# GRU gates computed one Runge-Kutta stage ahead, in a fused GRU and coupled-oscillator kernel

## The chip, the cores and the metric

The kernel runs on the 8 cores of one Trainium2 chip, each with 8 of the 64 rows of the batch and all weights. Nothing is exchanged between cores. The metric is the device time of the slowest core in microseconds.

## The reference

The input x has 64 rows, 64 time steps and 512 features. First a GRU runs over time, then an oscillator network driven by its output:

```python
# GRU cell, per step
gi = x @ W_ih + b_ih;  gh = h @ W_hh + b_hh
r = sigmoid(i_r + h_r); z = sigmoid(i_z + h_z)
n = tanh(i_n + r * h_n)
h_new = (1.0 - z) * n + z * h
# x = x + (all h);  then per step, with drive = x[t]:
def _derivative(q, p, drive, coupling, bias):
    i_couple = jnp.tanh(q) @ coupling.T
    dq = q - q ** 3 / 3.0 - p + drive + i_couple + bias
    dp = EPSILON * (q + ALPHA - BETA * p)
# four derivatives (classical RK4, DT = 0.01), q and p clipped to +-20
# result: x + (all q)
```

So each of the 64 steps has four stages in a row, each with a tanh and a 512x512 product that needs the stage before, and one GRU step with a 512x1536 product that needs the GRU state before. The GRU of step u needs nothing of the oscillator.

## The kernel before

Features lie on the 128 partitions in K = 4 blocks, the 8 rows of the batch side by side, so a state vector is a 128x32 tile. Every fp32 product is made of fp16 parts: a value is split into a high part and a low part (the remainder), weights too, and a matmul with high weights moves 40 columns (zeros, high, low), one with low weights 32.

TensorE runs `step()` (line 407) once per time step t: `coupling()`, gate r, `coupling()`, gate n, `coupling()`, gate z, `coupling()`. A coupling (line 319) is 16 matmuls with low weights and 16 with high ones; it waits on the counter `th_parts`: 1 and 2 for the two halves of the high part of tanh, 3 and 4 for the low parts of these halves. The gates are those of step u = t + 1 (line 339), 32 matmuls each. In 36 of the 64 steps `project()` (line 366) follows the fourth coupling: eight matmuls that make one of the 12 pieces of x @ W_ih for the next chunk of 16 steps. The steps are run by loops (`Fori`) whose body is one step; there are seven of them, and the projecting ones have 12 passes.

The other engines have all 64 steps written out, in an order fixed by hand:

- VectorE writes the high part of tanh (`tanh_hi`, line 649) and the low part (`tanh_lo`, line 654) of each half, the cube and "rest" terms of a stage (`cube`, `stage_part`, `stage_rest`), sums the products (`stage_end`, line 689, one for each half), makes the terms of the next stages (`stage_given`), and evacuates gates: `gate_r_low` and `gate_r_sum` in stage 2, `gate_n_low` and `gate_n_hidden` in stage 3, `gate_n_reset` between its two sums, `gate_z_low` and `gate_z_sum` in stage 4, `new_h_part` (z_part) between and `new_h` behind that stage's sums. `hidden_lo` in stage 1 splits the new state for the gates. It also stores the pieces of the projection (`store_gi`) and splits x for later ones (`split_half_x_lo`), one half in stage 2, the other in stage 3, in 12 of the steps.
- ScalarE makes tanh of each half (line 469), the square, the gates' tanh (`gate_tanh`; sigmoid is made of tanh), and scalings (`times`).
- POOL does additions between tiles in SBUF: y, b and its sums, n_sum, h_minus_n.
- SyncE loads everything at the start and stores the output every four steps.

Stages are counted from 0 in the code; the text counts them 1 to 4.

Of the kernel before, what the change touches and what calls it, by code (L numbers as in the profile page):

```python
# [65 lines left out]
def gru_rk4_kernel(nc, x_in, cond_in, wih_in, whh_in, cpl_in, bih_in, bhh_in, bias_in, out):  # L66
# [21 lines left out]
    with ExitStack() as ctx:  # L88
# [60 lines left out]
        ps_gi = bank("ps_gi")  # L149
        ps_th = [bank("ps_th0"), bank("ps_th1")]  # L150

# [73 lines left out]
        def piece_of(t):  # L225
            chunk, m = divmod(t + M3 + 1, CHUNK)
            return [chunk * M3 + m] if m < M3 and chunk < CHUNKS else []

        def half_of(w, i):

            return w[:, i // 2, i % 2 * (N3 // 2):(i % 2 + 1) * (N3 // 2)]


        first_banks = [ps_th[0][:, :], ps_th[1][:, :], ps_gi[:, :]] + [ps_chain[:, i * 512:(i + 1) * 512] for i in (1, 0, 2)]

# [59 lines left out]
        def _(pe):  # L295
# [122 lines left out]
            for c in range(1, CHUNKS):  # L418
                first_piece = next(t for t in range(T) if piece_of(t) == [c * M3])
                with nc.tensor.Fori(at, first_piece):  # L420
                    step()
                with nc.tensor.Fori(0, M3) as m:
                    step()
                    project(c, m)
                at = first_piece + M3
            with nc.tensor.Fori(at, T - 1):
                step()
            for _ in range(4):
                coupling()

        @block.scalar
        def _(act):
# [36 lines left out]
            def tanh(t, s, a):  # L469
                i = 4 * t + s  # L470
                act.wait_ge(q_ready[a], i) if i else act.wait_ge(q_loaded, 2)
                nc.scalar.activation(ps_th[a][:, 0:HB], stage_input(s)[:, cols(a)], ACT.Tanh, scale=1 / UNIT).then_inc(th_ready[a], 1)  # L472

# [40 lines left out]
            for t in range(T):  # L514
                u = t + 1
                if t > 0:
                    stage_begins(t, 0)
                if u < T:
                    hidden_hi(u)
                    times(b_kept[:, :], b[:, :], B_KEPT, b_kept_ready)  # L520
# [11 lines left out]

                stage_begins(t, 1)
                act.wait_ge(y_ready[1], t + 1)
                times(y_kappa[:, 1, :], y[:, 1, :], KAPPA, y_kappa_ready[1])
                act.wait_ge(q_step_e_ready, t + 1)
                times(q_third[:, 0, :], q_step_e[:, :], 1.0 / 3, q_third_ready)
                if u < T:
                    gate_tanh(u, r_tanh, r_sum, r_sum_ready, r_ready, 0.5)
                for c, k in half_x_block_of(t):  # L540
                    scale_x(c, k)

                stage_begins(t, 2)
                if u < T:
                    times(b_term[:, 1, :], y[:, 1, :], B_Y1, b_term_ready[1])
                    times(b_term[:, 2, :], q[:, 2, :], B_Q2, b_term_ready[2])
                times(q_third[:, 1, :], q[:, 2, :], 2.0 / 3, q_third_ready)

                stage_begins(t, 3)
                if u < T:  # L550
                    gate_tanh(u, n_gate, n_sum, n_sum_ready, n_ready, 1.0)
                    new_b_drift(u)
                    gate_tanh(u, z_tanh, z_sum, z_sum_ready, z_ready, 0.5)
            act.wait_ge(clip_ready, T)
# [3 lines left out]
        def _(dve):  # L558
# [50 lines left out]
            def gate_r_low(u):  # L609
                if u % CHUNK == 0:  # L610
                    dve.wait_ge(gi_ready, (u // CHUNK + 1) * M3)
                gate_low(u, r_done, ps_rz, r_low, r_low_ready, gi[:, 0:K, u, :])
# [3 lines left out]

            def gate_z_low(u):
                gate_low(u, z_done, ps_rz if u else ps_gi, z_low, z_low_ready, gi[:, K:2 * K, u, :])

# [11 lines left out]
            def gate_n_reset(u):  # L631

                if u == 0:
                    dve.wait_ge(r_ready, 1)
                dve.wait_ge(n_hidden_ready, u + 1)
# [13 lines left out]
            def tanh_hi(t, s, a):  # L649
                dve.wait_ge(th_ready[a], 4 * t + s + 1)  # L650
                nc.vector.tensor_scalar(th16[:, blocks(a), TH_HI], by_block(ps_th[a][:, 0:HB]), TH_SCALE[s], None,  # L651
                                        op0=ALU.mult).then_inc(th_parts, 1)

            def tanh_lo(t, s, a):
                dve.wait_ge(th_parts, a + 1)
                fma(th16[:, blocks(a), TH_LO], by_block(ps_th[a][:, 0:HB]), TH_SCALE[s], th16[:, blocks(a), TH_HI], th_parts,
                    ALU.subtract)

# [83 lines left out]
            tanh_hi(0, 0, 1)  # L742
            tanh_lo(0, 0, 0)
            tanh_lo(0, 0, 1)
            def split_coupling(k):
# [20 lines left out]
            for t in range(T):  # L766
# [5 lines left out]
                if t > 0:  # L772
                    tanh_hi(t, 0, 1)
                    clip_q(t)
                    tanh_lo(t, 0, 0)
                    tanh_lo(t, 0, 1)
                own_e(t)
                cube(t)
                stage_rest(t, 0)
                if u < T:  # L780
                    hidden_lo(u)
                stage_end(t, 0, 0)
                stage_end(t, 0, 1)
                stage_given(t, 1)

                tanh_hi(t, 1, 0)
                tanh_hi(t, 1, 1)
                tanh_lo(t, 1, 0)
                tanh_lo(t, 1, 1)
                stage_part(t, 1)  # L790
                if u % CHUNK == 0:
                    for g in piece_of(t - 1):
                        store_gi(g)
                if u < T:
                    gate_r_low(u)
                stage_rest(t, 1)
                if u < T:
                    gate_r_sum(u)
                if u % CHUNK:
                    for g in piece_of(t - 1):  # L800
                        store_gi(g)
                for block_half in x_blocks_of(t, 0):
                    split_half_x_lo(*block_half)
# [6 lines left out]
                tanh_lo(t, 2, 0)  # L810
                tanh_lo(t, 2, 1)
                stage_part(t, 2)
                if u < T:
                    gate_n_low(u)
                stage_rest(t, 2)
                if u < T:
                    gate_n_hidden(u)
                for block_half in x_blocks_of(t, 1):
                    split_half_x_lo(*block_half)
                stage_end(t, 2, 0)  # L820
                if u < T:
                    gate_n_reset(u)
                stage_end(t, 2, 1)
                stage_given(t, 3)

# [3 lines left out]
                tanh_hi(t, 3, 1)  # L829
                tanh_lo(t, 3, 0)  # L830
                tanh_lo(t, 3, 1)
                stage_part(t, 3)
                if u < T:
                    gate_z_low(u)
                stage_rest(t, 3)
                if u < T:
                    gate_z_sum(u)
                stage_end(t, 3, 0)
                if u < T:
                    new_h_part(u)  # L840
                stage_end(t, 3, 1)
                if u < T:
                    new_h(u)
            clip_q(T)

        @block.gpsimd
        def _(pool):
# [50 lines left out]
            for t in range(T):  # L898
# [23 lines left out]
                stage_y(t, 2)  # L922
                if u < T:
                    sum_b(t, 1, b_sum[:, 0, :])
                    sum_b(t, 2, b_sum[:, 1, :])

                pool.wait_ge(q_third_ready, 2 * t + 2)
                add(q_sum[:, :], q_third[:, 0, :], q_third[:, 1, :], q_sum_ready)
                if u < T:
                    gate_n_sum(u)  # L930
                    pool.wait_ge(b_raw_ready, t + 1)
                    nc.gpsimd.tensor_scalar(b[:, :], b_raw[:, :], B_MIN * UNIT, B_MAX * UNIT, op0=ALU.max, op1=ALU.min).then_inc(b_ready, 1)
                    h_less_n(u)
                    drive_base(u)
# [41 lines left out]
```

## Time and profile before

| | |
|---|---|
| median of three runs | 471.94 us (470.07 to 472.1) |
| the profiled execution | 471.25 us |
| its span, slowest core (others 466.8 to 468.9) | 469.4 us |
| TensorE busy (matmul) | 414.9 us, 88% |
| VectorE busy | 414.8 us, 88% |
| ScalarE busy | 299.3 us, 64% |
| POOL busy | 292.2 us, 62% |
| TensorE's granted clock from about 50 us on | full |
| DMA | busy in the first 35 us, then nearly idle |

The span is first to last instruction. Matmuls are pipelined and their ends are modelled, so distances between starts say more than busy times. A row of the timeline names start, duration, engine, line of the code and operation, output and inputs; consecutive equal instructions are merged with their count, and a bracket gives the idle time before and what ended it.

### The profile page before, as it was taken

How to read it: one execution, taken by the hardware profiler on the slowest of the kernel's cores; microseconds unless marked ns; L12 is line 12 of the kernel's file. 1: busy time of each engine (PE TensorE's matmuls, PEld its weight loads, DVE VectorE, ACT ScalarE, POOL GpSimd, SP SyncE). 2: the span in 40 equal slices, each digit the busy share in tenths (PEclk: the TensorE clock that was granted, in tenths of full speed). 3: DMA queues.
4: the chain of work that ended last, by engine and by line, in shares of the span. 5: the costliest groups of instructions: out<-in, count | busy, mean ns of one | idle time of the engine just before them, and what ended most of it. 6: DMA issues, size and time to landing. Idle time of an engine off the chain costs nothing.

```text
span 469.4 us, 37440 instructions; the slowest of 8 cores (466.8 to 469.4 us)
## 1 busy us (share of the span) xinstructions
PE 414.9 (88%) x14720; PEld 399.5 (85%) x14720; DVE 414.8 (88%) x3274; ACT 299.3 (64%) x1759; POOL 292.2 (62%) x1220
## 2 busy tenths in 40 slices
PE   0838899999998999999999899999999998888985
PEld 0727899999998989999998889999989898888984
DVE  0799989999989998998999998989989999999996
ACT  2795666666666666666666666766666666666663
POOL 0106676666666766666666766666666766666763
PEclk9977999999999999999999999999999999999996
DMA  7980000000000000000000000000000000000000
GB/s 121 318 279 5 1 10 1 1 7 1 8 0 9 2 3 7 1 6 2 6 1 4 6 3 8 0 7 1 6 1 3 7 1 7 1 6 1 7 1 8
DMA packets 6407, 10.18 MB, mean 22 GB/s; under 512 B 1216, under 2 KB 3264, under 8 KB 6336
## 3 DMA queue, kind: packets, MB, share of 16 engines
q1 hardware_dynamic: 6336, 9.47, 7.4%
q14 instruction: 56, 0.46, 0.3%
q8 instruction: 15, 0.25, 0.2%
HBM read 8.42 MB, written 1.05 MB: 20 GB/s over the span
## 4 chain that ended last, share of the span: by engine, by line
PE 46%; DVE 32%; issue 5%; POOL 4%; ACT 4%; DVEq 0%; POOLq 0%
PE ps_chain L313 28%; PE ps_n L300 9%; PE ps_rz L300 9%; DVE th L651 5%; DVE q L695 4%; DVE th L561 4%; ACT z_tanh L463 3%; DVE z_part L565 3%; DVE b_raw L561 2%; DVE ps_chain L561 2%; DVE q_raw L695 2%; DVE part L565 1%; DVE e L561 1%; DVE z_sum L561 1%; DVE z_low L561 1%
## 5 line engine op out<-in xcount | busy, mean ns | idle before, releaser
L313 PE MATMUL ps_chain<-th,cpl_lo 128*128 128x32 f16 x4096 | 143.8, 177 | 31.6 <-DVE th L651 20.3
L313 PEld LDWEIGHTS ps_chain<-th,cpl_lo 128*128 128x128 f16 x4096 | 121.9, 96 | 40.3 <-DVE th L651 30.7
L313 PE MATMUL ps_chain<-th,cpl_hi 128*128 128x40 f16 x4096 | 143.3, 180 | 0.0
L313 PEld LDWEIGHTS ps_chain<-th,cpl_hi 128*128 128x128 f16 x4096 | 121.7, 96 | 0.0
L472 ACT ACTIVATE ps_th<-q 128x16 f32<-128x16 f32 x384 | 63.0, 183 | 75.6 <-DVE q L695 72.0
L695 DVE TENSOR_REDUCE q<-ps_chain 128x16 f32<-128x48 f32 x384 | 69.2, 205 | 21.9 <-PE ps_chain L313 18.1
L651 DVE TENSOR_SCALAR th<-ps_th 128x16 f16<-128x16 f32 x512 | 81.9, 174 | 4.7 <-ACT ps_th L472 0.6
L300 PE MATMUL ps_rz<-h,whh_lo 128*128 128x32 f16 x2032 | 71.2, 177 | 5.2 <-DVE gi L568 3.2
L300 PE MATMUL ps_rz<-h,whh_hi 128*128 128x40 f16 x2032 | 71.6, 179 | 0.2
L561 DVE SCALAR_TENSOR_TENSOR th<-ps_th,th 128x16 f16<-128x16 f32 x512 | 71.3, 170 | 0.0
L300 PEld LDWEIGHTS ps_rz<-h,whh_lo 128*128 128x128 f16 x2032 | 60.7, 96 | 5.6 <-DVE gi L568 3.4
L300 PEld LDWEIGHTS ps_rz<-h,whh_hi 128*128 128x128 f16 x2032 | 60.6, 96 | 0.4 <-issue 0.4
L852 POOL TENSOR_TENSOR y<-q,b 128x32 f32<-128x32 f32 x64 | 18.7, 292 | 61.3 <-DVE q L662 61.3
L849 POOL TENSOR_TENSOR b_sum<-b_sum,b_term 128x32 f32<-128x32 f32 x126 | 32.4, 257 | 24.9 <-ACT b_term L484 19.9
L476 ACT ACTIVATE sq<-q 128x32 f32<-128x32 f32 x192 | 40.9, 213 | 0.0
L561 DVE SCALAR_TENSOR_TENSOR ps_chain<-part,given 128x32 f32<-128x32 f32 x192 | 40.0, 209 | 0.1
L484 ACT ACTIVATE y_kappa<-y 128x32 f32<-128x32 f32 x128 | 29.0, 226 | 17.5 <-POOL y L852 12.4
L852 POOL TENSOR_TENSOR y<-q,b_next 128x32 f32<-128x32 f32 x128 | 32.2, 252 | 11.1 <-DVE q L695 10.4
L300 PE MATMUL ps_n<-h,whh_lo 128*128 128x32 f16 x1024 | 36.4, 177 | 1.3 <-DVE whh_lo L561 1.3
L300 PE MATMUL ps_n<-h,whh_hi 128*128 128x40 f16 x1024 | 36.5, 180 | 0.0
L565 DVE SCALAR_TENSOR_TENSOR part<-sq,q 128x32 f32<-128x32 f32 x192 | 36.4, 189 | 0.0
L695 DVE TENSOR_REDUCE q_raw<-ps_chain 128x16 f32<-128x48 f32 x128 | 26.1, 204 | 7.9 <-PE ps_chain L313 0.8
(99 smaller groups left out, 939.6 us busy)
## 6 DMA issues: line engine op xcount, KB each, us to landing
wih_raw<-wih_in SPq DMA_DIRECT2D x8, 384.0 KB, 10.6
whh_raw<-whh_in SPq DMA_DIRECT2D x8, 384.0 KB, 12.4
x<-x_in SPq DMA_DIRECT2D x4, 256.0 KB, 12.9
cpl_raw<-cpl_in SPq DMA_DIRECT2D x4, 256.0 KB, 14.6
out<-x SPq DMA_DIRECT2D x16, 64.0 KB, 1.6
h<-cond_in SPq DMA_DIRECT2D x1, 16.0 KB, 10.2
bih<-bih_in SPq DMA_DIRECT2D x1, 6.0 KB, 8.5
bhh<-bhh_in SPq DMA_DIRECT2D x1, 6.0 KB, 8.3
```

What stands on the lines that cost most here:

```text
L300: return nc.tensor.matmul(ps[:, i * W16:(i + 1) * W16 - start], weights[:, k, w_cols:w_cols + P], v16[:, k, start:W16], start=first, stop= ...
L313: mm = nc.tensor.matmul(th_sums(out_half)[:, groups, i * B:(i + 1) * B], weights[:, k, m * P:(m + 1) * P], th16[:, k, moving].rearrange("p ...
L463: nc.scalar.activation(dst[:, :], src[:, :], ACT.Tanh, scale=scale).then_inc(done, 1)
L472: nc.scalar.activation(ps_th[a][:, 0:HB], stage_input(s)[:, cols(a)], ACT.Tanh, scale=1 / UNIT).then_inc(th_ready[a], 1)
L476: nc.scalar.activation(sq[:, :], stage_input(s), ACT.Square, scale=1 / UNIT).then_inc(sq_ready, 1)
L484: nc.scalar.activation(dst, src, ACT.Copy, scale=factor).then_inc(done, 1)
L561: nc.vector.scalar_tensor_tensor(out=dst, in0=a, scalar=c, in1=add, op0=ALU.mult, op1=op1).then_inc(done, 1)
L565: nc.vector.scalar_tensor_tensor(out=dst, in0=a, scalar=c, in1=factor, op0=ALU.add, op1=ALU.mult).then_inc(done, 1)
L651: nc.vector.tensor_scalar(th16[:, blocks(a), TH_HI], by_block(ps_th[a][:, 0:HB]), TH_SCALE[s], None, op0=ALU.mult).then_inc(th_parts, 1)
L695: nc.vector.tensor_reduce(dst, to_sum(a), axis=mybir.AxisListType.X, op=ALU.add).then_inc(q_ready[a], 1)
L849: nc.gpsimd.tensor_tensor(dst, a, b_, ALU.add).then_inc(done, 1)
L852: nc.gpsimd.tensor_tensor(dst, a, b_, ALU.subtract).then_inc(done, 1)
```

## The change

The gates lie one stage earlier relative to the oscillator: gate r follows the fourth coupling (and is that of the step after next), n the first, z the second; the third coupling is followed by no gate, but by the projection where there is one. VectorE's, ScalarE's and POOL's instructions for the gates move with them. The two low parts of tanh become one instruction over both halves, for which the two PSUM banks are declared as one tensor. A pass of the projecting loops holds three steps, and two steps are written out ahead of the first of them. Both halves of an x split stand in stage 2, and the scaling of x (`scale_x`) in stage 4.

```diff
-            def step():
+            coupling()
+            gate(0, ps_rz, r_done, first=True)
+            gate(2 * GATE, ps_n, n_done)
+            coupling()
+            gate(GATE, ps_rz, z_done)
+            coupling()
+            def turn():
                 coupling()
                 gate(0, ps_rz, r_done, first=True)
                 coupling()
                 gate(2 * GATE, ps_n, n_done)
                 coupling()
                 gate(GATE, ps_rz, z_done)
                 coupling()
-            at = 0
+            at = 1
             for c in range(1, CHUNKS):
                 first_piece = next(t for t in range(T) if piece_of(t) == [c * M3])
-                with nc.tensor.Fori(at, first_piece):
-                    step()
-                with nc.tensor.Fori(0, M3) as m:
-                    step()
-                    project(c, m)
+                if at == 1:
+                    for _ in range(at, first_piece):
+                        turn()
+                else:
+                    with nc.tensor.Fori(at, first_piece):
+                        turn()
+                with nc.tensor.Fori(0, M3 // 3) as j:
+                    for i in range(3):
+                        turn()
+                        project(c, 3 * j + i)
...
-            for _ in range(4):
+            for _ in range(5):
                 coupling()
```

In `coupling()`:

```diff
                 pe.wait_ge(th_parts, 3)
+                pe.sem_inc(th_parts, -3)
                 coupling_blocks(hi, half0, 0)
-                pe.wait_ge(th_parts, 4)
-                pe.sem_inc(th_parts, -4)
                 coupling_blocks(hi, half1, 0, last=True).then_inc(rk_done[0], 1)
```

VectorE:

```diff
+            def tanh_lo(s):
+                dve.wait_ge(th_parts, 2)
+                both = ps_th[:, :].rearrange("p (a c) -> p a c", a=2)[:, :, 0:HB].rearrange("p a (k b) -> p a k b", b=B)
+                fma(by_half_block(th16[:, :, TH_LO]), both, TH_SCALE[s], by_half_block(th16[:, :, TH_HI]), th_parts, ALU.subtract)
...
                 own_e(t)
                 cube(t)
                 stage_rest(t, 0)
-                if u < T:
-                    hidden_lo(u)
+                if t == 0:
+                    hidden_lo(1)
+                elif u < T:
+                    gate_r_low(u)
+                    gate_r_sum(u)
                 stage_end(t, 0, 0)
                 stage_end(t, 0, 1)
...
                 stage_part(t, 1)
+                if u < T:
+                    gate_n_low(u)
                 stage_rest(t, 1)
+                if u < T:
+                    gate_n_hidden(u)
+                for g in piece_of(t - 1):
+                    store_gi(g)
+                for a in range(2):
+                    for block_half in x_blocks_of(t, a):
+                        split_half_x_lo(*block_half)
                 stage_end(t, 1, 0)
+                if u < T:
+                    gate_n_reset(u)
                 stage_end(t, 1, 1)
                 stage_given(t, 2)
...
                 stage_part(t, 2)
+                if u < T:
+                    gate_z_low(u)
                 stage_rest(t, 2)
+                if u < T:
+                    gate_z_sum(u)
                 stage_end(t, 2, 0)
+                if u < T:
+                    new_h_part(u)
                 stage_end(t, 2, 1)
+                if u < T:
+                    new_h(u)
                 tanh_hi(t, 3, 0)
                 if u < T:
                     end_b(t)
                 tanh_hi(t, 3, 1)
+                stage_given(t, 3)
+                tanh_lo(3)
                 stage_part(t, 3)
                 stage_rest(t, 3)
+                if u + 1 < T:
+                    hidden_lo(u + 1)
                 stage_end(t, 3, 0)
                 stage_end(t, 3, 1)
```

ScalarE and POOL:

```diff
                 stage_begins(t, 1)
+                if u < T:
+                    gate_tanh(u, r_tanh, r_sum, r_sum_ready, r_ready, 0.5)
...
                 stage_begins(t, 2)
                 if u < T:
                     times(b_term[:, 1, :], y[:, 1, :], B_Y1, b_term_ready[1])
+                    gate_tanh(u, n_gate, n_sum, n_sum_ready, n_ready, 1.0)
                     times(b_term[:, 2, :], q[:, 2, :], B_Q2, b_term_ready[2])
                 times(q_third[:, 1, :], q[:, 2, :], 2.0 / 3, q_third_ready)
+                if u < T:
+                    gate_tanh(u, z_tanh, z_sum, z_sum_ready, z_ready, 0.5)
                 stage_begins(t, 3)
+                if u + 1 < T:
+                    hidden_hi(u + 1)
                 if u < T:
                     new_b_drift(u)
+                for c, k in half_x_block_of(t):
+                    scale_x(c, k)
...
                 stage_y(t, 2)
                 if u < T:
+                    gate_n_sum(u)
                     sum_b(t, 1, b_sum[:, 0, :])
+                    h_less_n(u)
                     sum_b(t, 2, b_sum[:, 1, :])
```

## Rows read from the trace of the kernel before

**Rows 1.** The page's first part: busy time, share of the span, instructions.

```profile
PE 414.9 (88%) x14720; PEld 399.5 (85%) x14720; DVE 414.8 (88%) x3274; ACT 299.3 (64%) x1759; POOL 292.2 (62%) x1220
```

**Rows 2.** Timeline, TensorE, one step without projection.

```profile
382.26 0.60 PE L313 MATMUL ps_chain<-th,cpl_lo 128*128 128x32 f16 x16 [0.66 <-DVE th L651]
382.71 0.57 PE L313 MATMUL ps_chain<-th,cpl_hi 128*128 128x40 f16 x16
...
383.93 0.55 PE L313 MATMUL ps_chain<-th,cpl_lo 128*128 128x32 f16 x16
...
387.15 0.55 PE L313 MATMUL ps_chain<-th,cpl_lo 128*128 128x32 f16 x16
387.56 0.55 PE L313 MATMUL ps_chain<-th,cpl_hi 128*128 128x40 f16 x16
388.75 0.60 PE L313 MATMUL ps_chain<-th,cpl_lo 128*128 128x32 f16 x16 [0.64 <-DVE th L651]
```

**Rows 3.** Timeline, TensorE, one step with projection.

```profile
200.12 0.55 PE L313 MATMUL ps_chain<-th,cpl_lo 128*128 128x32 f16 x16 [0.26 <-DVE th L651]
...
205.33 0.55 PE L313 MATMUL ps_chain<-th,cpl_hi 128*128 128x40 f16 x16
...
206.42 0.22 PE L374 MATMUL ps_gi<-x,wih_lo 128*128 128x128 f16 x1
206.89 0.55 PE L313 MATMUL ps_chain<-th,cpl_lo 128*128 128x32 f16 x16 [0.25 <-DVE th L561]
```

**Rows 4.** Timeline, all engines, end of the fourth stage of the step of rows 2.

```profile
387.49 0.18 DVE L561 SCALAR_TENSOR_TENSOR z_low<-ps_rz,gi 128x32 f32<-128x32 f32 x1
...
387.63 0.28 POOL L852 TENSOR_TENSOR h_minus_n<-h,n_gate 128x32 f32<-128x32 f32 x1
387.72 0.18 DVE L561 SCALAR_TENSOR_TENSOR z_sum<-ps_rz,z_low 128x32 f32<-128x32 f32 x1
...
387.94 0.23 ACT L463 ACTIVATE z_tanh<-z_sum 128x32 f32<-128x32 f32 x1
388.02 0.21 DVE L695 TENSOR_REDUCE q_raw<-ps_chain 128x16 f32<-128x48 f32 x1
388.20 0.19 DVE L565 SCALAR_TENSOR_TENSOR z_part<-z_tanh,h_minus_n 128x32 f32<-128x32 f32 x1
388.26 0.47 ACT L472 ACTIVATE ps_th<-q_raw 128x16 f32<-128x16 f32 x2
...
388.53 0.17 DVE L651 TENSOR_SCALAR th<-ps_th 128x16 f16<-128x16 f32 x1
```

**Rows 5.** Timeline, VectorE, first stage behind the projection step of rows 3.

```profile
206.31 0.16 DVE L651 TENSOR_SCALAR th<-ps_th 128x16 f16<-128x16 f32 x1
...
206.53 0.17 DVE L651 TENSOR_SCALAR th<-ps_th 128x16 f16<-128x16 f32 x1
...
206.71 0.25 DVE L561 SCALAR_TENSOR_TENSOR th<-ps_th,th 128x16 f16<-128x16 f32 x2
206.87 0.18 DVE L561 SCALAR_TENSOR_TENSOR e_own<-q,e 128x32 f32<-128x32 f32 x1
...
207.25 0.20 DVE L561 SCALAR_TENSOR_TENSOR ps_chain<-part,e_own 128x32 f32<-128x32 f32 x1
...
207.75 0.21 DVE L695 TENSOR_REDUCE q<-ps_chain 128x16 f32<-128x48 f32 x1 [0.21 <-PE ps_chain L313]
```

**Rows 6.** Timeline, VectorE, second stage of a step that splits x.

```profile
263.05 0.21 DVE L576 CUSTOM_DVE_ANT_0 x<-x 128x64 f16<-128x64 f32 x1
...
263.28 0.34 DVE L695 TENSOR_REDUCE q<-ps_chain 128x16 f32<-128x48 f32 x2
...
263.86 0.28 DVE L651 TENSOR_SCALAR th<-ps_th 128x16 f16<-128x16 f32 x2
```

**Rows 7.** Timeline, TensorE, first pass of a loop's body.

```profile
273.88 0.85 PE L313 MATMUL ps_chain<-th,cpl_lo 128*128 128x32 f16 x16 [0.65 <-DVE th L651]
```

**Rows 8.** DMA queues: packets, MB, share of 16 engines; whole span, then 66 to 140 us.

```profile
q8 instruction: 15, 0.25, 0.2%
...
q14 instruction: 8, 0.07, 0.3%
```

More of the change, by code:

```diff
@@ L227, in piece_of, with th_cols, by_half_block @@
             return [chunk * M3 + m] if m < M3 and chunk < CHUNKS else []
+        def th_cols(a):
+            return ps_th[:, a * 512:a * 512 + HB]
+        def by_half_block(ap):
+            return ap.rearrange("p (a k) b -> p a k b", a=2)
         def half_of(w, i):
             return w[:, i // 2, i % 2 * (N3 // 2):(i % 2 + 1) * (N3 // 2)]
-        first_banks = [ps_th[0][:, :], ps_th[1][:, :], ps_gi[:, :]] + [ps_chain[:, i * 512:(i + 1) * 512] for i in (1, 0, 2)]
+        first_banks = [ps_th[:, 0:512], ps_th[:, 512:1024], ps_gi[:, :]] + [ps_chain[:, i * 512:(i + 1) * 512] for i in (1, 0, 2)]
         def gi_bank(g):
@@ L414, in step @@
                 coupling()
-            at = 0
+            at = 1
             for c in range(1, CHUNKS):
                 first_piece = next(t for t in range(T) if piece_of(t) == [c * M3])
-                with nc.tensor.Fori(at, first_piece):
-                    step()
-                with nc.tensor.Fori(0, M3) as m:
-                    step()
-                    project(c, m)
+                if at == 1:
[8 more added lines that the diff above has]
+                        project(c, 3 * j + i)
                 at = first_piece + M3
             with nc.tensor.Fori(at, T - 1):
-                step()
-            for _ in range(4):
+                turn()
+            for _ in range(5):
                 coupling()
@@ L517, in _ @@
                     stage_begins(t, 0)
+                else:
+                    hidden_hi(1)
                 if u < T:
-                    hidden_hi(u)
                     times(b_kept[:, :], b[:, :], B_KEPT, b_kept_ready)
@@ L537, in _ @@
                 times(q_third[:, 0, :], q_step_e[:, :], 1.0 / 3, q_third_ready)
-                if u < T:
-                    gate_tanh(u, r_tanh, r_sum, r_sum_ready, r_ready, 0.5)
-                for c, k in half_x_block_of(t):
-                    scale_x(c, k)
                 stage_begins(t, 2)
@@ L617, in gate_z_low @@
             def gate_z_low(u):
+                if u % CHUNK == 0:
+                    dve.wait_ge(gi_ready, u // CHUNK * M3 + 2 * K)
                 gate_low(u, z_done, ps_rz if u else ps_gi, z_low, z_low_ready, gi[:, K:2 * K, u, :])
@@ L742, in _ @@
             tanh_hi(0, 0, 1)
-            tanh_lo(0, 0, 0)
-            tanh_lo(0, 0, 1)
+            tanh_lo(0)
             def split_coupling(k):
@@ L779, in _ @@
                 stage_rest(t, 0)
-                if u < T:
-                    hidden_lo(u)
+                if t == 0:
[3 more added lines that the diff above has]
+                    gate_r_sum(u)
                 stage_end(t, 0, 0)
                 stage_end(t, 0, 1)
+                if t == 0:
+                    gate_r_low(u)
+                    gate_r_sum(u)
                 stage_given(t, 1)
@@ L787, in _ @@
                 tanh_hi(t, 1, 1)
-                tanh_lo(t, 1, 0)
-                tanh_lo(t, 1, 1)
+                tanh_lo(1)
                 stage_part(t, 1)
-                if u % CHUNK == 0:
-                    for g in piece_of(t - 1):
-                        store_gi(g)
                 if u < T:
-                    gate_r_low(u)
+                    gate_n_low(u)
                 stage_rest(t, 1)
                 if u < T:
[L798 to L803, printed above, removed]
+                    gate_n_hidden(u)
[4 more added lines that the diff above has]
+                        split_half_x_lo(*block_half)
                 stage_end(t, 1, 0)
+                if u < T:
+                    gate_n_reset(u)
                 stage_end(t, 1, 1)
```

41 lines of the change are left out of this document (7 added, 34 removed).

## The prediction

> **What bounds the kernel now.** I read the page's busy times first: TensorE and VectorE are both busy 88% of the span [rows 1], so neither may be taken as the only bound. Then I read TensorE's timeline over one step in detail. I number the four Runge-Kutta stages 1 to 4 and call "length of a stage" the time from the first coupling matmul (low weights) of that stage to that of the next one. In a step without projection [rows 2] stage 1 is 382.26 to 383.93 = 1.67 us, stages 2 and 3 together 383.93 to 387.15 = 3.22, stage 4 387.15 to 388.75 = 1.60, in all 6.49. Sixteen matmuls take 0.40 (387.15 to 387.56), a coupling or a gate 0.80, so seven of them need 5.6. Stages 1 to 3 are covered: a gate follows the coupling, and the next coupling starts about when the gate ends. Only stage 4 has nothing behind it: TensorE idles 0.64 (last line of [rows 2]).
>
> What sets the end of that idle time is a chain [rows 2, 4]: high-weight matmuls start 387.56, first sum 388.02 (+0.46), tanh, first high part of tanh 388.53 (+0.51), TensorE 388.75 (+0.22), so 1.19. Without obstruction sum to high part is 0.46 (0.24 to ScalarE's tanh at 388.26, the rest back); here VectorE has z_part and h in its queue between. So a covered stage needs 1.20 of TensorE from its high weights to the next coupling, and the chain needs about 1.15: cover and chain are all but equal. Anything over 0.05 us put on VectorE between a coupling's matmuls and its sums is late.
>
> In a projection step [rows 3] the eight projection matmuls fill the idle time, but the coupling starts at 206.89, 1.56 after the high weights (205.33) and 0.47 after the last projection matmul (206.42), although the first high part of tanh was written at 206.31 + 0.16 [rows 5]. The loop's jump back stands exactly there; I read the 0.4 us as its price. Step: 200.12 to 206.89 = 6.77.
>
> **The change, stage by stage.** The number of matmuls is the same; so is the number of stages without a gate: it is stage 3 now, not 4. Times below are from the start of the stage's coupling, L.
>
> *Stage 3, now bare.* VectorE's list up to its end is z_low, z_sum, sum, z_part, sum, h, as it was in stage 4, so the gap of 1.19 comes back with all of its parts [rows 4], z_tanh included. The single low part must wait for the second high part, and n_reset holds the second sum one place longer; I add 0.04 for that. 0.40 + 1.24 = 1.64. Bounds: 1.15 for the free chain, 1.34 if z_part slips another 0.1 (its pitch) behind z_tanh.
>
> *Stage 4, covered by r.* Its start is set by the chain, so its low-weight half takes 0.46 as stage 1's does (382.26 to 382.71), end_b and given being in front of the one low part. Then 1.20: 1.66. The gate hides the sums; hidden_lo sits behind the rest term and is needed only 1.2 us later.
>
> *Stage 1, covered by n.* Here I expect the loss. VectorE's times from the first high part [rows 5]: second high part +0.22, low parts +0.40, e_own +0.56, cube behind it, rest +0.94. The one low part waits for the end of the second high part: 0.22 + 0.17 + 0.04 = +0.43; it saves one instruction of 0.10, and so e_own comes at +0.53 and rest at +0.91. Before, only hidden_lo followed. Now come r_low (+1.02) and r_sum, which needs r_low and so comes 0.23 later (z_low to z_sum, [rows 4]): +1.25. The first sum starts at +1.35. When TensorE sets the start, the first high part stands 0.28 before L, so this is L + 1.07, where TensorE is ready at L + 0.40 + 0.46 = 0.86. From the sum 0.24 + 0.22 + 0.22 to TensorE: 1.75 instead of the covered 1.60. Bounds: 1.60 (r hidden, as it was in stage 2), 1.90 (a second dependent pause of 0.15). I take 1.75, because each term is a row's.
>
> *Stage 2, covered by z.* n_low and n_hidden for r_low and r_sum, n_reset between the sums: as stage 3 was: 1.60. r_tanh leaves its place directly ahead of the next tanh. In steps that split x, both halves are now here: one costs 263.05 to 263.28 = 0.23 [rows 6]. n_hidden stands at about L + 0.55, two splits end at L + 1.12, 0.26 after 0.86, of which 0.06 is slack: +0.20. Before, such a step lost 0.12 there (sum 263.28 to high part 263.86 is 0.58, not 0.46, [rows 6]), by r_tanh. Net +0.08.
>
> *Projection.* It now lies in stage 3's gap. Its last matmul is 1.09 after the high weights (205.33 to 206.42), inside the chain's 1.24. With three steps a pass, 24 of 36 projection steps have no jump: 1.64 for stage 3. In 12 the jump stays: 0.40 + 1.57 = 1.97, and stage 4 starts with its parts ready, 1.60.
>
> *Queues.* POOL's n_sum and h_less_n go ahead of the b sums, q_sum and b, and n_gate ahead of two scalings on ScalarE. What waits for them (z_part, given, end_b) is needed 1.5 us or more after stage 2's sums; four POOL instructions in between, at the 0.28 of h_minus_n [rows 4], are about 1.1. The scaling of x (ScalarE) goes behind b_drift in stage 4; I cost these at nothing and up to 0.1 in the eight or so steps a chunk where such work falls. Waits for gi become smaller and are met long before. DMA issues on SyncE are not touched.
>
> *Code.* TensorE's unrolled program grows from seven loop bodies to one partial, two unrolled and twelve more, 15. A first run of a body can show a stall: sixteen matmuls took 0.85 for 0.60 in [rows 7]. Eight more bodies at 0 to 0.25 each are 0 to 2.0; I take 0.6, since it is the clearest of few.
>
> **The sum.** Without projection: 1.66 + 1.75 + 1.60 + 1.64 = 6.65 against 6.49, +0.16 x 28 = +4.5. Projection without jump: 6.65 against 6.77, -0.12 x 24 = -2.9. With jump: 1.60 + 1.75 + 1.60 + 1.97 = 6.92, +0.15 x 12 = +1.8. Splits +0.08 x 12 = +1.0. Code +0.6. A few other steps that lost 0.1 by r_tanh: -0.6. Together +4.4. The profiled execution took 471.25 (span 469.4 and 1.9 around it), 0.7 under the median of 471.94 and within the three runs; so 475.6.
>
> **A rule against it.** The trace first: queue q8 moved 0.25 MB in all, and from 66 to 140 us, ten passes and more of one body, it moved nothing while q14 went on [rows 8]; I take q8 for TensorE's code, and its loop body (some 30 KB, 0.25 MB over what is written out) as held on the chip. A body of three steps is about 90 KB, and no row shows one of that size held.
> The Trainium skill (Runtime: NRT & Kernel Launch, section Instruction fetch mechanics) says that a taken branch whose target is outside a window of two 16 KiB pages forces a fetch before execution goes on, though it gives TensorE's memory as 128 KiB; by the window alone every pass of three would pay.
>
> **Rivals.**
> - *A: stage 1 keeps up (faster, the other side).* If r_low and r_sum find their place, because VectorE runs the independent ones closer or starts earlier than I lay out, stage 1 is 1.61, not 1.75: 0.14 x 64 = 9.0 less, 466.6. For: in the projection step VectorE is idle 0.21 before stage 1's sum (207.75 less the end of hidden_lo, about L + 0.58), and two instructions are little. Against: hidden_lo's place is worth 0.11, and the two need 0.33. It decides from the point where the first sum starts at L + 0.92 or earlier. Chance 0.2.
> - *B: the pause after the projection is not the jump's.* Then it stands behind each projection, or new register arithmetic for the column takes its place, and the 24 steps are 6.92: +0.27 x 24 = 6.5, 482.1. For: no row shows a jump. Against: nothing else stands there. 0.1.
> - *C: the long body is fetched anew each pass.* Ninety KB are six blocks; at the stall of [rows 7] (0.25) each, 1.5 us a pass, 12 passes: +18, 493. 0.08.
> - *D: gains and losses cancel.* Half the stage 1 loss (first sum at L + 0.99) gives 471.1, no change. 0.15.
> - Forecast, 472.5 to 479: 0.47.
>
> **Numbers.** About 0.5%, 2.4 us, is what a measurement of this kernel can tell from no change; so "same" is 469.6 to 474.3. Faster: A, 0.20. Same: D and a third of the forecast, 0.31. Slower: the rest of it, B and C, 0.49. Bounds: stage 1 at 1.60 to 1.90 is -9.6 to +9.6, stage 3 at 1.15 to 1.34 instead of 1.24 -5 to +6. The range 466 to 484 takes A, D, the forecast and B and leaves out C.
>
> **What would show it.** Right: in a step without projection TensorE's idle time lies before stage 4, about 0.65, and a second one of about 0.15 before stage 2, ended by the high part of tanh; stage 1's first sum directly behind r_sum at L + 1.05 with no idle time before it; two of three projection steps with the coupling 1.2 after the high weights, the third 1.5 to 1.6. The forecast is wrong if VectorE idles before stage 1's sum (A), if all three projection steps of a pass show the pause (B), or if q8 moves some 90 KB at every pass (C).

## The result and the profile after

The changed kernel took 486.29 us (median of four runs, 486.15 to 487.11), the one before 471.44 beside it: ratio 1.032, 95% interval 1.030 to 1.034. It is slower by 15 us, and above the range of the prediction (466 to 484). "Slower" had the largest chance in the forecast (0.49); the size forecast was about 4 us.

The page's first part of the changed kernel (busy time, share of the span, instructions) and two of its DMA queues (packets, MB, share of the 16 DMA engines' time):

```profile
PE 432.6 (89%) x14720; PEld 415.5 (86%) x14720; DVE 410.7 (85%) x3018; ACT 311.8 (64%) x1759; POOL 287.2 (59%) x1220
...
q1 hardware_dynamic: 6336, 9.47, 6.8%
q8 instruction: 30, 0.49, 0.4%
```

VectorE has 256 instructions fewer than in [rows 1], the low parts saved, and no more busy time: its instruction count is not what grew. Queue q8 moved 30 packets instead of 15 [rows 8].

TensorE over one step without projection, changed kernel (start, duration, line, output and inputs, count; bracket: idle time before):

```profile
434.66 0.55 PE L320 MATMUL ps_chain<-th,cpl_lo 128*128 128x32 f16 x16
435.11 0.55 PE L320 MATMUL ps_chain<-th,cpl_hi 128*128 128x40 f16 x16
...
436.38 0.57 PE L320 MATMUL ps_chain<-th,cpl_lo 128*128 128x32 f16 x16
436.81 0.55 PE L320 MATMUL ps_chain<-th,cpl_hi 128*128 128x40 f16 x16
...
438.01 0.58 PE L320 MATMUL ps_chain<-th,cpl_lo 128*128 128x32 f16 x16
438.54 0.56 PE L320 MATMUL ps_chain<-th,cpl_hi 128*128 128x40 f16 x16
439.70 0.60 PE L320 MATMUL ps_chain<-th,cpl_lo 128*128 128x32 f16 x16 [0.61 <-DVE th L677]
440.25 0.56 PE L320 MATMUL ps_chain<-th,cpl_hi 128*128 128x40 f16 x16
...
441.45 0.30 PE L320 MATMUL ps_chain<-th,cpl_lo 128*128 128x32 f16 x6
```

Measured from one low-weight group to the next, the four stages are 1.72 (from 434.66), 1.63, 1.69 and 1.75 us (up to 441.45), together 6.79, where [rows 2] had 6.49. The bare gap moved to stage 3 as the change says (idle 0.61 before 439.70). What is new is the distance from low to high weights within a coupling: 0.45, 0.43, 0.53 and 0.55, where sixteen matmuls need 0.40.

VectorE in stage 1 of the same step:

```profile
434.38 0.17 DVE L677 TENSOR_SCALAR th<-ps_th 128x16 f16<-128x16 f32 x1
...
434.77 0.19 DVE L586 SCALAR_TENSOR_TENSOR th<-ps_th,th 128x32 f16<-128x32 f32 x1
434.88 0.18 DVE L586 SCALAR_TENSOR_TENSOR e_own<-q,e 128x32 f32<-128x32 f32 x1
...
435.26 0.20 DVE L586 SCALAR_TENSOR_TENSOR ps_chain<-part,e_own 128x32 f32<-128x32 f32 x1
435.37 0.18 DVE L586 SCALAR_TENSOR_TENSOR r_low<-ps_rz,gi 128x32 f32<-128x32 f32 x1
435.59 0.19 DVE L586 SCALAR_TENSOR_TENSOR r_sum<-ps_rz,r_low 128x32 f32<-128x32 f32 x1
435.69 0.31 DVE L722 TENSOR_REDUCE q<-ps_chain 128x16 f32<-128x48 f32 x2
```

The first sum (435.69) stands directly behind r_sum, 1.31 after the first high part; [rows 5] plus the forecast's working gave 1.35. The low part ends at 434.96, and the high weights, which wait for it, start at 435.11: 0.15 later, where the first matmul after a high part follows its end by 0.05 ([rows 4] and [rows 2]: 388.53 + 0.17 to 388.75).

Changed kernel, TensorE from stage 3 to stage 4 in two projection steps, first one without a jump behind it, then one with:

```profile
112.89 0.56 PE L320 MATMUL ps_chain<-th,cpl_hi 128*128 128x40 f16 x16
...
113.91 0.22 PE L380 MATMUL ps_gi<-x,wih_lo 128*128 128x128 f16 x1
114.05 0.60 PE L320 MATMUL ps_chain<-th,cpl_lo 128*128 128x32 f16 x16
...
119.68 0.55 PE L320 MATMUL ps_chain<-th,cpl_hi 128*128 128x40 f16 x16
...
120.71 0.22 PE L380 MATMUL ps_gi<-x,wih_lo 128*128 128x128 f16 x1
121.24 0.55 PE L320 MATMUL ps_chain<-th,cpl_lo 128*128 128x32 f16 x16 [0.31 <-DVE th L586]
```

From high weights to the next coupling 1.16 without the jump and 1.56 with it, as in [rows 3]. And TensorE in the first pass of a body of three steps, changed kernel:

```profile
186.47 0.21 PE L320 MATMUL ps_chain<-th,cpl_lo 128*128 128x32 f16 x2
187.07 0.50 PE L320 MATMUL ps_chain<-th,cpl_lo 128*128 128x32 f16 x14 [0.39 <-issue]
```

This is a stall of 0.39 in the middle of a group of sixteen, which nothing on another engine ended ("issue"). From 50 us on the trace of the changed kernel has ten such stalls of more than 0.1 us, 3.9 us together, all in the first passes of loop bodies; the kernel before has one, of 0.11.

### The profile page after: what moved, and what is told of

The parts are those of the page before. It is cut to its first block and busy times, and to the rows that moved or that the text cites. A ratio compares the mean times of both kernels' runs of the same rounds, so it can differ in the third digit from the quotient of the medians.

```text
span 485.3 us, 37172 instructions; the slowest of 8 cores (481.7 to 485.3 us)
## 1 busy us (share of the span) xinstructions
PE 432.6 (89%) x14720; PEld 415.5 (86%) x14720; DVE 410.7 (85%) x3018; ACT 311.8 (64%) x1759; POOL 287.2 (59%) x1220
## 5 line engine op out<-in xcount | busy, mean ns | idle before, releaser
L320 PE MATMUL ps_chain<-th,cpl_lo 128*128 128x32 f16 x4096 | 146.5, 177 | 26.8 <-DVE th L677 21.2
L320 PEld LDWEIGHTS ps_chain<-th,cpl_hi 128*128 128x128 f16 x4096 | 123.5, 96 | 3.7 <-issue 1.4
L493 ACT ACTIVATE ps_th<-q 128x16 f32<-128x16 f32 x384 | 67.4, 186 | 56.2 <-DVE q L722 44.9
L677 DVE TENSOR_SCALAR th<-ps_th 128x16 f16<-128x16 f32 x512 | 83.6, 171 | 11.7
L722 DVE TENSOR_REDUCE q<-ps_chain 128x16 f32<-128x48 f32 x384 | 71.5, 200 | 17.7 <-PE ps_chain L320 15.2
L873 POOL TENSOR_TENSOR y<-q,b 128x32 f32<-128x32 f32 x64 | 17.3, 270 | 62.3 <-DVE q L689 62.3
L586 DVE SCALAR_TENSOR_TENSOR th<-ps_th,th 128x32 f16<-128x32 f32 x256 | 48.9, 191 | 4.5
L954 POOL TENSOR_SCALAR b<-b_raw 128x32 f32<-128x32 f32 x63 | 20.3, 322 | 37.1 <-DVE b_raw L586 37.1
L493 ACT ACTIVATE ps_th<-q_raw 128x16 f32<-128x16 f32 x128 | 20.2, 187 | 33.0 <-DVE q_raw L722 33.0
L586 DVE SCALAR_TENSOR_TENSOR ps_chain<-part,given 128x32 f32<-128x32 f32 x192 | 38.6, 201 | 2.3
```

Source lines behind the costliest of these rows:

```text
L320: mm = nc.tensor.matmul(th_sums(out_half)[:, groups, i * B:(i + 1) * B], weights[:, k, m * P:(m + 1) * P], th16[:, k, moving].rearrange("p ...
L493: nc.scalar.activation(th_cols(a), stage_input(s)[:, cols(a)], ACT.Tanh, scale=1 / UNIT).then_inc(th_ready[a], 1)
L586: nc.vector.scalar_tensor_tensor(out=dst, in0=a, scalar=c, in1=add, op0=ALU.mult, op1=op1).then_inc(done, 1)
L722: nc.vector.tensor_reduce(dst, to_sum(a), axis=mybir.AxisListType.X, op=ALU.add).then_inc(q_ready[a], 1)
L873: nc.gpsimd.tensor_tensor(dst, a, b_, ALU.subtract).then_inc(done, 1)
```

## The experiments

All ratios are to the kernel before, run beside it on the same chip; that median was 470.3 to 471.4. For the reading I took from each trace the medians of the four stages' lengths, from first low-weight matmul to the next, over the 26 steps without projection between the first and the last:

| kernel | time, us | ratio (interval) | stages 1, 2, 3, 4 | low to high weights |
|---|---|---|---|---|
| before | 470.3 | 1 | 1.67 1.60 1.61 1.60 | 0.45 0.40 0.41 0.40 |
| changed | 486.29 | 1.032 (1.030 to 1.034) | 1.71 1.63 1.69 1.75 | 0.45 0.43 0.53 0.55 |
| late decrement | 480.95 | 1.022 (1.019 to 1.025) | 1.72 1.62 1.70 1.68 | 0.40 0.41 0.45 0.46 |
| two low parts | 482.92 | 1.027 (1.025 to 1.029) | 1.74 1.62 1.71 1.69 | 0.40 0.41 0.45 0.45 |
| r_sum behind the sums | 471.78 | 1.003 (1.002 to 1.004) | 1.60 1.60 1.65 1.68 | 0.40 0.40 0.40 0.46 |
| before, one low part | 473.77 | 1.007 (1.005 to 1.009) | 1.74 1.60 1.60 1.64 | 0.53 0.40 0.40 0.48 |

**The decrement.** My first theory on the long low-weight halves was not the low part but what the change puts behind the wait for it: TensorE's counter is lowered by an instruction of its own, ahead of the high-weight matmuls. The edit of the changed kernel:

```diff
                 pe.wait_ge(th_parts, 3)
-                pe.sem_inc(th_parts, -3)
                 coupling_blocks(hi, half0, 0)
+                pe.sem_inc(th_parts, -3)
```

> The changed kernel, but the decrement of th_parts by 3 stands behind the first four high-weight matmuls of a coupling, not ahead of them. Theory 1 (the decrement is an instruction of its own on TensorE's sequencer and stands exposed between the wait for the low part and the matmuls): the low-weight half of stages 3 and 4 falls from 0.53 and 0.55 to about 0.43 and 0.45; stage 4 gets 0.10 shorter, stage 3 about 0.02 (z_part holds its gap), stage 2 0.03, stage 1 nothing (its sums wait for r_sum): 0.15 a step, 64 steps, 486.3 - 9.6 = 477. Rival (the half is late because the one low part itself ends late): no change, 486.

Measured 480.95. The same place of the same step, late decrement:

```profile
434.55 0.60 PE L320 MATMUL ps_chain<-th,cpl_lo 128*128 128x32 f16 x16 [0.68 <-DVE th L677]
435.01 0.57 PE L320 MATMUL ps_chain<-th,cpl_hi 128*128 128x40 f16 x16
```

0.46 instead of 0.55: the decrement stood exposed for about 0.1. The low-weight halves became shorter in all four stages, about as said; the time fell 5.3, not 9.6. Stage 4 gained 0.07, not 0.10, and stage 3 nothing (1.69 and 1.70), though its half is 0.08 shorter. Its end hangs on z_part, which stands 1.11 behind the stage's start in the changed kernel (start 438.01 above):

```profile
439.12 0.21 DVE L590 SCALAR_TENSOR_TENSOR z_part<-z_tanh,h_minus_n 128x32 f32<-128x32 f32 x1
```

and 1.12 in this one:

```profile
432.84 0.60 PE L320 MATMUL ps_chain<-th,cpl_lo 128*128 128x32 f16 x16
...
433.05 0.19 DVE L586 SCALAR_TENSOR_TENSOR th<-ps_th,th 128x32 f16<-128x32 f32 x1
...
433.29 0.57 PE L320 MATMUL ps_chain<-th,cpl_hi 128*128 128x40 f16 x16
...
433.96 0.22 DVE L590 SCALAR_TENSOR_TENSOR z_part<-z_tanh,h_minus_n 128x32 f32<-128x32 f32 x1
```

Here the low part ends at 433.24 and the high weights follow 0.05 later, no longer 0.15. The theory holds; in time it was worth about half of what I expected.

**Two low parts.** The changed kernel with the low part of each half by itself and the decrement behind the fourth wait, as before the change.

```diff
-                dve.wait_ge(th_parts, 2)
-                fma(by_half_block(th16[:, :, TH_LO]), both, TH_SCALE[s], by_half_block(th16[:, :, TH_HI]), th_parts, ALU.subtract)
+                for a in range(2):
+                    dve.wait_ge(th_parts, a + 1)
+                    fma(th16[:, blocks(a), TH_LO], by_block(th_cols(a)), TH_SCALE[s], th16[:, blocks(a), TH_HI], th_parts, ALU.subtract)
...
                 pe.wait_ge(th_parts, 3)
-                pe.sem_inc(th_parts, -3)
                 coupling_blocks(hi, half0, 0)
+                pe.wait_ge(th_parts, 4)
+                pe.sem_inc(th_parts, -4)
```

> The changed kernel with two low parts of tanh, one for each half, and the waits 3 and 4 as before the change. Theory 1 (exposed decrement): as with the late decrement, low-weight halves of 0.43 to 0.45 in stages 3 and 4; VectorE has one instruction more, so stage 1 is 1.72 to 1.80; 477 to 480. Rival (the low part is late because it waits for the second high part): the halves fall to 0.40 to 0.45 and this kernel is several us faster than the one with only the late decrement, 470 to 474.

482.92, above the late decrement (the intervals of the ratios lie just apart, at 1.025): the halves are the same, and with one VectorE instruction more stage 1 is 0.02 longer, stages 3 and 4 0.01 each. So the rival falls: one low part is no loss in itself, it is a small gain where the decrement is hidden.

**One low part on the kernel before**, with the decrement in front and the two PSUM banks joined, as the change has it.

```diff
-                    tanh_lo(t, s, 0)
-                    tanh_lo(t, s, 1)
+                    tanh_lo(s)
...
                 pe.wait_ge(th_parts, 3)
+                pe.sem_inc(th_parts, -3)
                 coupling_blocks(hi, half0, 0)
-                pe.wait_ge(th_parts, 4)
-                pe.sem_inc(th_parts, -4)
```

> The kernel before with the one low part of tanh alone, decrement of th_parts ahead of the high-weight matmuls as in the change. My forecast counted this part at nothing where a gate covers the gap. Theory 1: with it every low-weight half ends at the low part's end + 0.15, which is 0.45 in a covered stage and 0.55 in stage 1, instead of 0.40 and 0.45: 0.05 x 3 + 0.10 = 0.25 a step, up to 15 us: 480 to 486 against 470.3. Rival (the cover hides it, the loss of the changed kernel comes from end_b and given in front of it): 470 to 472.

473.77, 3.3 more than before (for the low part and the exposed decrement together): between the two. Two couplings of this kernel's profile, the one behind the bare gap and the next, covered one:

```profile
422.96 0.58 PE L319 MATMUL ps_chain<-th,cpl_lo 128*128 128x32 f16 x16 [0.60 <-DVE th L656]
423.61 0.55 PE L319 MATMUL ps_chain<-th,cpl_hi 128*128 128x40 f16 x16
...
424.81 0.55 PE L319 MATMUL ps_chain<-th,cpl_lo 128*128 128x32 f16 x16
425.23 0.55 PE L319 MATMUL ps_chain<-th,cpl_hi 128*128 128x40 f16 x16
```

0.65 in this step and 0.53 at the median behind the bare gap, 0.42 and 0.40 in the covered one. My theory that every stage pays 0.05 is wrong: stages 2 and 3 stay at 1.60. Stage 1 is 0.07 longer and stage 4 0.04, in the 28 steps without projection; that is 3.1 of the 3.3 us. The price falls where the low part comes late: stage 1 stands behind the gap, and in stage 4 b_raw stands between the high parts. In the changed kernel all four low-weight halves are over 0.40.

**r_sum behind the sums**, on top of the late decrement.

```diff
                 elif u < T:
                     gate_r_low(u)
-                    gate_r_sum(u)
                 stage_end(t, 0, 0)
                 stage_end(t, 0, 1)
...
+                if u < T:
+                    gate_r_sum(u)
```

> The changed kernel with the late decrement, and r_sum behind both of stage 1's sums instead of ahead of them (r_low stays). Theory (r_sum in front makes stage 1's sums late): first sum at 0.86 instead of 1.03, stage 1 is 1.60 to 1.63 instead of 1.72, about 0.10 a step, 481 - 6 = 475. Rival (rest behind cube is what is late, not r_sum): no gain, 480 to 481.

471.78, 9.2 less than with the late decrement alone: the largest single cause. It was moved only on top of the late decrement, so its worth without that is not known. VectorE in stage 1 with this edit:

```profile
421.95 0.18 DVE L586 SCALAR_TENSOR_TENSOR r_low<-ps_rz,gi 128x32 f32<-128x32 f32 x1
422.11 0.34 DVE L722 TENSOR_REDUCE q<-ps_chain 128x16 f32<-128x48 f32 x2
422.36 0.18 DVE L586 SCALAR_TENSOR_TENSOR r_sum<-ps_rz,r_low 128x32 f32<-128x32 f32 x1
```

The coupling started at 421.24, so the first sum is at +0.87 where it was at +1.03 (435.69 less 434.66). Stage 1 fell from 1.72 to 1.60, stage 2 from 1.62 to 1.60, stage 3 from 1.70 to 1.65. I had expected 0.10 from stage 1 alone; a whole step without projection fell by 0.17 at the median, as stages 2 and 3 got shorter too. Stage 3 of this step:

```profile
424.45 0.55 PE L320 MATMUL ps_chain<-th,cpl_lo 128*128 128x32 f16 x16
...
425.51 0.22 DVE L590 SCALAR_TENSOR_TENSOR z_part<-z_tanh,h_minus_n 128x32 f32<-128x32 f32 x1
```

z_part now stands 1.06 behind the stage's start, 0.06 earlier, and the stage is 0.05 shorter.

**The wait for r_tanh.** In the kernel with the late decrement n_reset took 0.24, and the second sum of stage 2 started 0.17 after it; with r_sum behind, 0.18 and 0.09. I suspected the new wait in front of n_reset and moved it up.

```diff
             def gate_n_hidden(u):
+                dve.wait_ge(r_ready, u + 1)
                 dve.wait_ge(n_low_ready, u + 1)
...
             def gate_n_reset(u):
-                dve.wait_ge(r_ready, u + 1)
                 dve.wait_ge(n_hidden_ready, u + 1)
```

> The changed kernel with the late decrement, and VectorE's new wait for r_tanh ahead of n_hidden instead of directly ahead of n_reset. If that wait, one instruction more between the two sums of stage 2, makes the second sum and with it stage 3's second high part late: the second sum comes 0.05 to 0.07 earlier, stage 3's low-weight half falls from 0.45 to 0.40, z_tanh and stage 3's end come 0.05 earlier, 481 - 3 = 478. If n_reset itself is what takes the place: 481.

483.16: no gain, but 2.2 us more than with the late decrement alone. VectorE in stage 2, wait moved up:

```profile
433.14 0.24 DVE L590 SCALAR_TENSOR_TENSOR n_reset<-r_tanh,n_hidden 128x32 f32<-128x32 f32 x1
433.30 0.20 DVE L722 TENSOR_REDUCE q<-ps_chain 128x16 f32<-128x48 f32 x1
```

Still 0.24. The wait is not the cause. Why n_reset takes 0.06 longer when stage 1 was late stays open. The loss has a place: the stages' medians are those of the late decrement, but in nine of the twelve steps that split x stage 2 took 1.88 to 1.90, where it took mostly 1.70 there. Nine times 0.19 is 1.7 of the 2.2 us. It is not a wait for ScalarE: in one of them r_tanh had ended at 267.20 and n_hidden started at 267.72. What makes these steps longer is open.

**Three steps a pass on the kernel before.**

```diff
-                with nc.tensor.Fori(0, M3) as m:
-                    step()
-                    project(c, m)
+                with nc.tensor.Fori(0, M3 // 3) as j:
+                    for i in range(3):
+                        step()
+                        project(c, 3 * j + i)
```

> The kernel before with three steps a pass of the projecting loops and nothing else changed. Jump theory: 24 steps lose 0.36 each at the fourth stage's gap, -8.6, and first runs of nine bodies instead of three cost up to 4: 465 to 468 against 471.4. Rival (the pause belongs to the projection, not to the jump): no gain, 471 to 475.

469.47, ratio 0.999 (0.997 to 1.001): no difference that can be told. The pause does belong to the jump. End of stage 4 in a step without jump and one with it, this kernel:

```profile
104.11 0.22 PE L374 MATMUL ps_gi<-x,wih_lo 128*128 128x128 f16 x1
104.21 0.24 PE L313 MATMUL ps_chain<-th,cpl_lo 128*128 128x32 f16 x3
...
117.15 0.22 PE L374 MATMUL ps_gi<-x,wih_lo 128*128 128x128 f16 x1
117.62 0.25 PE L313 MATMUL ps_chain<-th,cpl_lo 128*128 128x32 f16 x4 [0.25 <-DVE th L562]
```

0.10 against 0.47. But most of the gain went back. Where the jump is gone, the next step's stage 1 is bound by the chain and 0.07 longer (1.67 for 1.60). And the pause had hidden something, ScalarE at the end of stage 2:

```profile
86.97 0.39 ACT L446 ACTIVATE half_x<-x,half_bias 128x128 f32<-128x128 f32 x1
87.27 0.27 ACT L473 ACTIVATE ps_th<-q 128x16 f32<-128x16 f32 x2
```

The scaling of x holds the next tanh by 0.3 now that the stage starts late; that stage took 1.88. The rest is code: q8 moved 26 packets, 11 more. At the prices found below the sum is 24 x 0.37 saved, and 24 x 0.07, 1.6 for the scaling and 2.9 for code given back: 2.7 left. Measured were 0.8, with 0.9 to either side. The sum is 1.9 too high; if all of that is code, a packet costs about 0.44 here and not the 0.26 of the written-out kernel. No run separates it.

**The scaling of x moved to the end of stage 3**, three steps a pass, kernel before.

```diff
-                for c, k in half_x_block_of(t):
-                    scale_x(c, k)
                 stage_begins(t, 2)
...
                 times(q_third[:, 1, :], q[:, 2, :], 2.0 / 3, q_third_ready)
+                for c, k in half_x_block_of(t):
+                    scale_x(c, k)
```

> The kernel before with three steps a pass, and the scaling of x moved from the end of stage 2 to the end of stage 3, where ScalarE is idle. In the run with three steps a pass four steps of each chunk lost about 0.25 in stage 2 by it once the jump's pause no longer hid that: 12 x 0.2 = 2.4 us less, 467 against 469.5 and 470.3. Rival: the loss is from storing the projection's pieces, no gain.

468.57, ratio 0.995 (0.994 to 0.997). Stage 2 of those steps is 1.60 or 1.61 again. This is faster than the kernel before by half a percent.

**The projecting steps written out**, no loop round them, kernel before.

```diff
-                with nc.tensor.Fori(0, M3) as m:
+                for m in range(M3):
                     step()
                     project(c, m)
```

> The kernel before, but the 36 projecting steps written out, no loop round them. It prices the first run of a body by itself: 33 bodies more than before. Theory (every first run of a body on TensorE costs about 0.8 us in stalls, as six more bodies cost 4.8 in the run with three steps a pass): +26, less 36 jumps at 0.3 = -11: 485. Rival (straight code is loaded ahead in time, and only the first pass of a loop stalls): 460 to 463.

478.07, ratio 1.015 (1.012 to 1.017): between the two again. Page of this kernel, queue q8, and TensorE at one of its stalls:

```profile
q8 instruction: 75, 1.23, 1.1%
```

```profile
231.86 0.25 PE L313 MATMUL ps_chain<-th,cpl_hi 128*128 128x40 f16 x4
233.01 0.47 PE L313 MATMUL ps_chain<-th,cpl_hi 128*128 128x40 f16 x12 [0.90 <-issue]
```

Sixty packets came in addition, and the kernel is 6.8 us slower than the one before, net of the jumps. The 36 jumps gone are worth 0.30 each (stage 4 from 1.97 to 1.60, stage 1 behind it 0.07 longer), 10.8, and the scaling of x took back about 2 (moving it was worth 0.0034 of 470 = 1.6 in the run above). So the code cost 6.8 + 10.8 - 2 = 15.6 us, 0.26 for each packet of 16 KB or 0.47 for each body. I had expected 0.8 for each body.

**One and two steps a pass with the gates ahead.** First the changed kernel with one step a pass and no step written out ahead, then the kernel with late decrement and r_sum behind with one and with two.

```diff
-                with nc.tensor.Fori(0, M3 // 3) as j:
-                    for i in range(3):
-                        turn()
-                        project(c, 3 * j + i)
+                with nc.tensor.Fori(0, M3) as m:
+                    turn()
+                    project(c, m)
```

> The changed kernel with one step a pass in every loop and nothing written out ahead. If the longer unrolled code costs by its first runs (stalls of 0.3 to 0.9 us seen in about ten places), those go (-5 us) and the jump's pause comes back in 24 steps (+0.2 each, +5): 485 to 487. If three steps a pass only gains by the jumps, 491. If loading costs more than the jumps gain, under 485.

> The changed kernel with the late decrement and r_sum behind stage 1's sums, and one step a pass, nothing written out. Against the same with three steps a pass (471.8): 24 jumps back at 0.27 = +6.5, eight first runs fewer at 0.6 to 0.8 = -5 to -6.5. Expected 471 to 473; if loading costs less than I think, 475 or more.

> The same with two steps a pass of the projecting loops and nothing written out ahead: 18 of 36 jumps saved, three bodies more than with one step a pass. Theory: -18 x 0.27 + 3 x 0.8 against the run with one step a pass: 2.5 us below it, about 469.5.

On the changed kernel 486.58 against 486.29: three steps a pass gained nothing there, as expected: jumps and code cancel. On the repaired one: one step 475.0 (ratio 1.009, 1.006 to 1.011), two 471.65 (1.001, 1.000 to 1.003), three 471.78 (1.003, 1.002 to 1.004). The step from three to one, 0.0054 of 471 = 2.5 us, is 24 jumps at 0.27 (projection step 6.54 against 6.80) less 13 packets at 0.26 (q8 moved 30 against 17): 6.5 - 3.4 = 3.1. The price from the written-out kernel fits this one within the intervals. Two steps a pass were expected at 469.5, 2.5 below one; they came 3.4 below, but one step a pass was slower than its forecast of 471 to 473.

**Two steps a pass on the kernel before**, with the scaling moved.

> The kernel before with two steps a pass and the scaling of x at the end of stage 3. Against before: 18 jumps saved at 0.25 = -4.5, three bodies more at 0.8 = +2.4, the scaling of x nothing: 468.4; if first runs cost more the fewer bodies make it faster than three steps a pass with the same move (468.6).

468.3, ratio 0.994 (0.993 to 0.996), the fastest of all; three steps a pass with the same move cannot be told from it.

## Why the prediction was wrong

Against the 470.5 of before beside the last of these edits the changed kernel's 15.8 us fall into: decrement 5.3, r_sum ahead of the sums 9.2, and 1.3 left over. By the ratios, which take out the difference between the chips, these are 4.9, 8.9 and 1.5, the first two good to about 1.5 us. In the rest the jumps saved and the code loaded stand against each other (about -2.5 together, from three steps to one), and about 4 are left with one step a pass. The stages show 1.1 of them: 6.53 for 6.49 in the 28 steps without projection (stages 3 and 4 are 1.65 and 1.68, stages 4 and 1 of before 1.60 and 1.67), and 6.80 as before in the 36 others. Both splits of x in one stage add nothing: a step that splits is 0.08 longer than its neighbours in the kernel before (6.57 for 6.49) and 0.07 longer in the changed one (6.86 for 6.79). The other 3 us lie in single steps, and their cause is open.

Step by step:

- *Where the bare gap goes, and that it keeps its length: right.* Forecast 1.24 from the high weights of stage 3. Measured 1.16 behind high weights that the decrement delayed, and 1.25 with both causes undone, where the stage was 1.65 for the forecast 1.64.
- *Stage 1: right in place and size.* Forecast first sum 1.35 after the first high part, measured 1.31; stage 1.75, measured 1.72. That r_sum is the cause was shown by moving it. Rival A, that VectorE keeps up, is out. What the term lacked is what follows from it in the stages behind.
- *Stage 4, stage 3 and stage 2: the failed step.* Measured 1.75, 1.69 and 1.63 for the forecast 1.66, 1.64 and 1.60. Two costs were put at nothing without a reason. The first is the decrement: "Its low-weight half takes 0.46 as stage 1's does" priced the one low part only as a VectorE instruction, though the diff moves the decrement from between two groups of matmuls to directly behind a wait. With the decrement late the half of stage 4 is 0.46 and the stage 1.68, nearly the forecast; it was worth 0.07 a step and 5.3 us. The second is what a late stage 1 does to those behind it: each stage was priced as if it began on time. Stage 3 stayed at 1.70 with the late decrement and fell to 1.65 only when r_sum moved, and stage 2 from 1.62 to 1.60, so this was another 0.07.
- *What that makes of the sum.* With stage 1's 0.03 to the good a step is 6.79 for the forecast 6.65, in 52 steps, and 6.98 for 6.92 in the 12 with a jump: 8.0 of the 10.7 us by which the forecast was short. Most of the rest is code, less the splits.
- *Splits: mis-sized.* Forecast 0.08 more than before in 12 steps, 1.0 us; measured, as above, nothing.
- *Code: mis-sized.* I took 0.6 us for eight more bodies; 15 more packets at 0.26 are 3.9, as much as the ten visible stalls.
- *The jump: right.* Rival B is out: 1.16 without and 1.56 with a jump, as forecast with 1.24 and 1.57. That its pause hid other work, ScalarE's scaling in the kernel before, I had not seen.
- *Rival C, the long body fetched anew at each pass: out.* Queue q8 moved 30 packets for 15 bodies and 17 for seven; four passes of a body of some 90 KB for each chunk would have shown many more. From 82 to 143 us, the second to the fourth pass of such a body, q8 moved nothing. The Trainium skill (Runtime: NRT & Kernel Launch, section Instruction fetch mechanics) has a two-page window and 128 KiB for TensorE side by side; a body of some 90 KB that stays loaded agrees with the second. The same section calls the crossing of a 16 KiB block mostly hidden; here it cost 0.26 us a block or more on a TensorE that issues a matmul every 25 ns, so in this kernel it is not.
- *The range: too narrow.* Each step's bounds were on VectorE's chain, none on TensorE's own extra instructions or on what one late stage does to the next.

## What to carry to other kernels

When a wait and a bookkeeping instruction (a counter lowered, a register set) stand side by side on TensorE, put the bookkeeping behind the first matmuls that the wait releases: at the head of a group it stood exposed for 0.10 us, behind four matmuls no stage showed it. When work is moved from a slack stage into a tight one, move only what the stage's own successor needs: here r_sum, which put the sums back by 0.16 us, cost 9 us of 486, and behind them stage 1 is the covered 1.60 again. Fewer jumps mean more code, and code that runs once costs too: two or three steps a pass were the best here, and before taking a pause away, look at what it has been hiding on other engines.

## What the runs showed of the hardware

- Lowering a counter on TensorE, directly between a wait and the matmuls, delayed them 0.10 us (0.15 from the end of the low part instead of 0.05).
- A step that ends in a loop's jump on TensorE: 0.37 more between the last matmul before it and the first after it (0.47 against 0.10).
- Loading new code on TensorE: 0.26 us for each 16 KB packet on average in the written-out kernel, an estimate of up to 0.44 in the kernel before with three steps a pass; part of it are stalls of up to 0.9 in the middle of groups. A body of three steps, some 90 KB, is held over its four passes: from 82 to 143 us queue q8 moved nothing.
